# An attention and soft-mixture kernel: token load moved, first key weights in two loads, second store on another queue

## What was changed

The load of the tokens `x` is issued behind the semaphore of the third warm-up transposition instead of ahead of it, in front of the second context load. The first load of Wk, 128 rows of 512 columns, becomes two of 256 columns each, with semaphores of their own; the third key product and ScalarE's copy of the weights wait for the second of them too. The store of the second batch is issued by ScalarE instead of SyncE.

```diff
+    s_k0_rest = sem("Wk_0_rest_loaded")
...
         sp.dma_start(cT[0][:, 0, :], ctxT[0, :, 0, :]).then_inc(s_ctx_in[0], 16)
+
+        sp.wait_ge(s_warm, 1)
         sp.dma_start(x_in[:], x).then_inc(s_x_in, 16)
-
-        sp.wait_ge(s_warm, 1)
         sp.dma_start(cT[0][:, 1, :], ctxT[0, :, 1, :]).then_inc(s_ctx_in[1], 16)
...
-        for b in range(B):
-            sp.wait_ge(s_sum, b + 1)
-            sp.dma_start(out[b], acc[:, b, :]).then_inc(s_out, 16)
+        sp.wait_ge(s_sum, 1)
+        sp.dma_start(out[0], acc[:, 0, :]).then_inc(s_out, 16)
         sp.wait_ge(s_out, 16 * B)
...
                 pe.wait_ge(s_k_in[0], 16)
+                if i == 2:
+                    pe.wait_ge(s_k0_rest, 16)
                 pe.matmul(take_turn("k", 0, i)[:, 0:MP], w_s[WK][:, 0, cut], cT[0][:, 0, :], start=True, stop=False)
...
             act.wait_ge(s_k_in[c], 16)
+            if c == 0:
+                act.wait_ge(s_k0_rest, 16)
             copy(ww[WK][:, 0, c, :], w_s[WK][:, c, :]).then_inc(s_wk_hi[c], 1)
...
-        act.dma_start(w_s[WK][:, 0, :], Wk[:, 0, :]).then_inc(s_k_in[0], 16)
+
+        act.dma_start(w_s[WK][:, 0, 0:2 * P], Wk[:, 0, 0:2 * P]).then_inc(s_k_in[0], 16)
+        act.dma_start(w_s[WK][:, 0, 2 * P:], Wk[:, 0, 2 * P:]).then_inc(s_k0_rest, 16)
         act.wait_ge(s_const, 1)
...
+        act.wait_ge(s_sum, B)
+        act.dma_start(out[1], acc[:, 1, :]).then_inc(s_out, 16)
```

## What the kernel has to compute

```python
x = x + xattn(layernorm(x), ctx, Wq, Wk, Wv, Wo, bo)      # 8 heads of 64, 112 tokens, 375 keys
x = x + ffn(layernorm(x), ...)                            # soft mixture, 16 experts of 64 slots
# xattn: q = xn @ Wq; k = ctx @ Wk; v = ctx @ Wv; softmax(q k^T / 8) v @ Wo + bo
# ffn:   logits = layernorm(x) . layernorm(slot_embeds); slots = x^T softmax_n(logits)
#        eout = (gelu(slots @ Wg + bg) * (slots @ Wu + bu)) @ Wd + bd
#        out  = softmax_es(logits) @ eout
```

## Baseline

| | |
|---|---|
| time, median of 3 runs | 168.63 us (168.59 to 168.69) |
| the profiled execution's own time | 168.22 us |
| its span on the slowest core, core 4 | 166.5 us |
| spans of the cores 0 to 7 | 163.6, 164.7, 164.7, 165.6, 166.5, 164.2, 164.2, 165.4 us |
| chain that ended last | PE 90%, DMA 4%, ACT 2% |
| PE busy | 156.4 us (94%) |
| x_in, issue to landing | 224 KB, 6.5 us |
| w_raw from in_Wk, two loads | 256 KB each, 6.4 us |

### Profiler output for the unedited kernel

One profiled execution on the slowest core, in us unless ns is written; L12 is line 12 of the kernel. 1 busy time (PEld: TensorE's weight loads), 2 busy tenths in 40 slices (PEclk: granted clock), 3 DMA queues, 4 the chain that ended last, 5 costly groups with the idle time before them and its releaser, 6 DMA issues.

```text
span 166.5 us, 3748 instructions; the slowest of 8 cores (163.6 to 166.5 us)
## 1 busy us (share of the span) xinstructions
PE 156.4 (94%) x1174; PEld 137.3 (82%) x1174; DVE 90.5 (54%) x222; ACT 78.9 (47%) x197; POOL 68.2 (41%) x91
## 2 busy tenths in 40 slices
PE   5299999999999969999999999999999999999992
PEld 4259776657988967477999999999999999999991
DVE  0063697558337638963646625767456263554453
ACT  3226165756522558596464435644463446452400
POOL 1263147769821133970041146515634465156000
PEclk9999999999999999999999999999999999999999
DMA  4889999302907880000019799998998998660001
GB/s 52 222 277 232 324 321 346 149 0 49 352 14 230 248 334 15 2 0 0 4 31 351 265 337 285 308 329 248 321 362 287 262 345 325 227 249 0 0 0 55
DMA packets 6578, 32.28 MB, mean 194 GB/s; under 512 B 736, under 2 KB 3392, under 8 KB 4384
## 3 DMA queue, kind: packets, MB, share of 16 engines
q1 hardware_dynamic: 6272, 31.53, 57.6%
q10 hardware_dynamic: 288, 0.52, 1.1%
HBM read 31.82 MB, written 0.23 MB: 193 GB/s over the span
## 4 chain that ended last, share of the span: by engine, by line
PE 90%; DMA 4%; ACT 2%; issue 1%; DVE 1%; DVEq 0%; ACTq 0%
PE banks L504 34%; PE banks L315 8%; PE banks L317 7%; PE banks L316 7%; PE banks L379 4%; PE banks L414 4%; PE banks L566 4%; DMA w_raw<-in_Wk 4%; PE banks L459 3%; PE banks L487 3%; PE banks L340 3%; PE banks L427 3%; PE banks L438 2%; PE banks L363 2%; PE banks L406 1%
## 5 line engine op out<-in xcount | busy, mean ns | idle before, releaser
L504 PEld LDWEIGHTS banks<-slots,weights_raw 128*128 128x128 f32 x512 | 59.1, 192 | 1.4 <-issue 1.0
L504 PE MATMUL banks<-slots,weights_raw 128*128 128x128 f32 x512 | 59.8, 275 | 0.3 <-ACT slots L676 0.3
L1265 POOL TENSOR_TENSOR down_halves<-weights_raw,down_halves 128x512 fp32r<-128x512 f32 x30 | 37.6, 1276 | 48.3 <-ACT down_halves L676 48.3
L1053 DVE SCALAR_TENSOR_TENSOR hidden<-banks,col_in,gate 128x128 f32<-128x128 f32 x64 | 18.0, 345 | 24.4 <-PE banks L504 24.4
L770 ACT ACTIVATE gate<-banks,col_in 128x128 f32<-128x128 f32 x64 | 18.3, 369 | 12.5 <-PE banks L504 12.4
L676 ACT ACTIVATE hidden_hi<-hidden 128x512 fp32r<-128x512 f32 x15 | 9.4, 630 | 29.2 <-DVE hidden L1053 27.0
L315 PE MATMUL banks<-down_halves,hidden_hi 128*128 128x256 f32 x60 | 18.2, 303 | 0.0
L317 PE MATMUL banks<-down_halves,hidden_lo 128*128 128x256 f32 x60 | 16.9, 282 | 0.0
L316 PE MATMUL banks<-down_halves,hidden_hi 128*128 128x256 f32 x60 | 16.9, 282 | 0.0
L866 DVE TENSOR_TENSOR hidden_lo<-hidden,hidden_hi 128x512 fp32r<-128x512 f32 x15 | 10.4, 692 | 10.3 <-ACT hidden_hi L676 10.2
L676 ACT ACTIVATE down_halves<-weights_raw 128x1024 fp32r<-128x1024 f32 x15 | 15.7, 1044 | 0.0
(11 more groups left out here) (122 smaller groups left out, 232.3 us busy)
## 6 DMA issues: line engine op xcount, KB each, us to landing
weights_raw<-in_experts SPq DMA_DIRECT2D x16, 1536.0 KB, 8.9
bd_row<-in_bd SPq DMA_DIRECT2D x16, 128.0 KB, 9.4
se_in<-in_slot_embeds SPq DMA_DIRECT2D x1, 1024.0 KB, 8.3
w_raw<-in_Wk ACTq DMA_DIRECT2D x2, 256.0 KB, 6.4
Wq_s<-in_Wq SPq DMA_DIRECT2D x1, 512.0 KB, 5.3
w_raw<-in_Wv SPq DMA_DIRECT2D x1, 512.0 KB, 5.3
Wo_s<-in_Wo SPq DMA_DIRECT2D x1, 512.0 KB, 8.8
ctxT<-in_ctxT SPq DMA_DIRECT2D x2, 188.0 KB, 5.7
```

The costliest lines, as they stand in the source:

```text
L504: mm = pe.matmul(dst[:, f * R:f * R + R], wraw[:, e % RING, first:first + P], expert_slots(c, e), start=c == 0, stop=c == DC - 1)
L1053: done = dve.scalar_tensor_tensor(out=hid[:, e % 2, f, :], in0=bank(GATE_UP_BANKS[UP])[:, f * R:f * R + R], scalar=bias_of(e, UP, f), in1= ...
L1265: done = pool.tensor_tensor(wd[:, e % DOWN_RING, 1, part], source, raw(wd[:, e % DOWN_RING, 0, part]), ALU.subtract)
```

## Measured

Run time went up by 0.72%.

The changed kernel takes 169.71 us (median; 169.03 us the lowest) against 168.59 us: 1.0072 of the kernel before, 95% interval 1.0049 to 1.0095. It is slower, by 0.7%. In its one execution far above the others (192.21 us) half of the cores got a lower clock, and executions of that kind, and any more than 1.5% above the fastest of the same kernel, are left out of every comparison here.

A forecast was written before the change was run, and what follows sets the result against it. After the opening TensorE was taken to bound the kernel, with 90% of the chain of waits. An earlier query projection (0.5 us) and the store (0.05 us) gave 168.63 - 0.55 = 168.1 us, range 167.4 to 168.8 us.

The forecast's parts named there:

- The keys start earlier, by about 0.5 us: First key product, 7.22 us on core 4: tokens issued 1.4 us later free up to 0.9 us, about 0.5 us taken.
- The tokens land 0 to 0.6 us later: Token load in the opening: lands 0 to 0.6 us later despite its later issue, the bytes ahead being much the same.
- The price of late tokens is paid at their transposition: Token branch: tokens normalised at 12.06 us, transposed at 13.07 us on core 4, so 1.0 us of room for later tokens.
- the sum: Whole kernel: 0.5 + 0.05 us gained, from 168.63 us to 168.1 us.
- The span is the start of the query projection plus 151.5 us: After the opening: on four cores the span is 151.3 to 151.8 us longer than the query projection's start.
- The store on ScalarE's queue: Kernel end, two stores issued in 0.82 us: ScalarE's queue saves about 0.1 us at most, 0.05 us in the sum.
- The way to a slower end that was named: Opening: tokens land a full 1.4 us later, near 9.5 us, transposition waits until about 13.6 us; 169.15 us; slower 0.16.

## Afterwards

### Why the prediction was wrong

Forecast was 168.1 us (167.4 to 168.8), a little faster; measured 169.71 us, 1.0072 of the kernel before. The main cause is idle time of TensorE in the middle of its first key products, and the lower clock behind the long stretches of it. TensorE starts these products 0.7 us earlier and then stands idle for 1.3 us in the mean, up to 3.2 us, because the tokens are used 1.7 us and the second context half 1.1 us later. In a second profiled execution the shape is the same and smaller: products 0.6 us earlier, 0.9 us idle in the mean and up to 2.1 us, tokens 1.1 us and context half 0.5 us later. The second halves of the products need low parts (float32 value less its rounded copy), which VectorE makes only after the token statistics. Behind a long idle stretch the granted clock of TensorE falls, to 0.50 on the slowest core.

On the slowest core of the profile the token transposition began only 0.17 us after that of the slowest core before (13.24 against 13.07 us), but the query projection 1.83 us after (16.84 against 15.01 us): 1.66 us of half clock out of 2.1 us of span. Over all eight cores of these two executions the mean span rose by 1.7 us: 1.0 us up to the transposition, 0.35 us from there to the query projection, where two cores ran at the lower clock, and 0.4 us of later waits. In the second profiled execution of the changed kernel it rose by 0.8 us: 0.5 us, 0.3 us and nothing. So the waiting is the larger part of the mean, and the clock the larger part on the slowest core of the first execution. Cores with a mean clock of 0.990 or less were 29 of 88 and 18 of 56 in the two comparisons of the changed kernel, against 1 of 160 and 0 of 152 in the kernel before. The slowest core, which sets the time, was one of them in 10 of 11 executions of the first comparison and in 3 of 7 of the second.

- The keys start earlier, by about 0.5 us, because the later tokens leave their bytes to the context and key weights. The size was right and more: 6.04 to 5.33 us in the mean, 7.22 to 5.94 us at the latest core. The reason was mostly another: with the token load alone moved, the keys started at 5.77 us, and with the key weights split and the tokens put back at 5.26 us. The split, which the forecast gave nothing of its own, brings most of it, so the size was partly luck.
- The tokens land 0 to 0.6 us later, as the bytes ahead of them are much the same. This step failed. VectorE took them up 1.7 us later in the mean (7.01 to 8.69 us), and 1.1 us later in the second execution. The later issue alone already costs more than was allowed: with the token load alone moved they were used at 7.83 us, 0.8 us later. The bytes were not the same either: the query weights are issued when the first context half has landed, so the gain at the front also let these 512 KB in earlier (their issue moved from 5.62 to 4.88 us in the mean), ahead of the tokens' end. With these weights held until the tokens had landed, the tokens were used at 7.94 us, 0.75 or 0.15 us earlier than in the two executions of the changed kernel, and the kernel took 1.0031 of the time before. So these bytes are at most the smaller half of the delay.
- The price of late tokens is paid at their transposition, where 1.0 us of room was left. This step failed too, and it is where the waiting was missed: it looked at the wrong place. TensorE takes its work in order, and the first thing it now waits for is the second half of the first key product. On the slowest core that half waited 3.24 us. The late second context half has its own part in this: on that core about 2.0 us of the wait would have been left with the statistics out of VectorE's way, an estimate from its rows. With VectorE's order turned round, the half started 0.5 to 1.0 us earlier than in the two executions of the changed kernel, but the tokens were normalised 1.0 to 1.6 us later, and the kernel took 1.0201.
- Nothing in the sum stood for the clock. With twelve identity transpositions put into the idle time and all else the same, 2 of 64 cores had a mean clock of 0.990 or less instead of 18 of 56. On a core where 3.27 us lay between the two halves, as long as on the slowest core without them (3.24 us), the way from the transposition to the query projection took 1.97 us instead of 3.60 us. That kernel still took 1.0057 against 1.0077 for the changed one, with the same mean span: how much of the total the clock makes beside the waiting is not settled, because the added transpositions cost up to 1.2 us on cores without idle time and the intervals overlap.
- The span is the start of the query projection plus 151.5 us. This held on five cores (151.2 to 151.8 us) and failed on three (152.4 to 152.8 us), where TensorE later waited 0.9 to 1.0 us once more: for the exponentials behind the late slot embeddings, for expert weights, and for the low part of the second batch's context. The core that waited for the exponentials is core 4, the slowest before: it started its query projection 1.6 us earlier, at full clock, and ended only 0.7 us earlier.
- The store on ScalarE's queue, about 0.05 us gained: 0.14 us in the mean.
- The way to a slower end that was named, tokens a full 1.4 us late and 169.15 us, had the right direction. On the slowest core the tokens were used at 9.44 us, as it says, but the transposition came at 13.24 us and not at about 13.6 us; the time was lost behind it, to the clock, which it lacked.

No part of the change is measurably slower alone: with the tokens put back (split key load and second store kept) the kernel took 0.999, with only the tokens moved 1.0013, and with everything 1.0072 and 1.0077 in two comparisons. Both intervals of the single parts include 1. The two single parts were compared side by side; the whole change was measured in other comparisons, each against the kernel before.

The Trainium skill, in "TensorE: Matmul & The Clock Gate", section "HAM oscillation — how this bites in real kernels", describes a kernel in which waits for DMA let TensorE fall back to half rate, so that the products behind the wait start cold. The trace agrees: a granted clock of 0.50 behind 3.2 us of idle time, and 1.00 where twelve added transpositions lay in it. In "DMA: Bandwidth & Descriptors", section "Issuing engines are not separate DMA queues", it says that transfers started by different engines run on the same 16 DMA engines and interleave. The trace fits: with the token load alone issued later, on SyncE's queue, the second key weights, which ScalarE issues, were used at 6.6 instead of 7.3 us in the mean.

### What to carry to other kernels

When a load is sped up, ask which other load waits for its landing: that one starts earlier too, and can take a share from whatever is needed next. When the work of an in-order engine is split into a first and a second part, an earlier first part alone gains nothing if the second waits for something else: here it only moved the idle time between the two (keys 0.78 us earlier, query projection 0.11 us earlier, with the tokens put back). On TensorE idle time in the opening can cost the clock behind it as well. Where eight cores decide by the slowest, look at the granted clock of each core over many executions, and count: one comparison here had a low-clock core as the slowest in 10 of 11 executions, the next in 3 of 7.

### What the runs showed that was not expected

- Idle time of TensorE does not always bring the clock down, but in the profiled executions no fall came without it. Seven profiled executions have no added transpositions, 56 cores in all. Between the first key product and the query projection 16 of these cores had an idle stretch of 2.0 to 3.4 us; on 11 of them the granted clock fell behind it (to 0.50 to 0.55 over 2 us), and on the other 5 and all 40 others it stayed at 0.995 or more. In the kernel with the query weights held back, core 1 idled 2.68 us with clock 1.00 throughout; in the changed kernel run again core 3 idled 2.03 us and had 0.985. The cores it hits differ from one execution of the same kernel to the next.
- The granted clock's column is not a record of the opening: it reads 1.00 from 4.70 to 8.90 us on core 0 of the changed kernel, while the pieces of the first key products, all of 376 columns, go from 0.63 us to 0.31 us each, as the starts of their weight loads show (the last line is three loads in 0.93 us):

```profile
6.13 0.34 PEld L342 LDWEIGHTS banks<-ctxT,w_raw 128*128 128x128 f32 x1 [0.29 <-issue]
...
6.76 0.34 PEld L342 LDWEIGHTS banks<-ctxT,w_raw 128*128 128x128 f32 x1 [0.29 <-issue]
...
7.38 0.93 PEld L342 LDWEIGHTS banks<-ctxT,w_raw 128*128 128x128 f32 x3 [0.29 <-issue]
```

- Where this change of pace falls differs: the same eight pieces took from 4.17 us (core 0) to 5.35 us (cores 2 and 5) in one execution of the changed kernel.
